# Late row transfers of an expert phase sent one at a time; weight preparation of the last combine moved later and partly to GpSimd

**Trace summary.** How to read it: one execution, slowest core, us unless ns; L and a number is a source line. 1 busy time by engine, 2 the same in 40 slices (tenths; PEclk the granted TensorE clock), 3 DMA queues, 4 the chain that set the end, 5 groups by cost and what they waited for, 6 DMA issues and landing times. The chain is left out here.

```text
span 2309.1 us, 53206 instructions
## 1 busy us (share of the span) xinstructions
PE 1926.2 (83%) x17062; PEld 1440.7 (62%) x17063; DVE 1641.8 (71%) x3124; ACT 1396.1 (60%) x3852; POOL 1295.1 (56%) x1120
## 2 busy tenths in 40 slices
PE   3477975664789448999999999967799999999996
PEld 1367862233688326777777777633477777777774
DVE  3756865766578457888887888634588787888883
ACT  2334542132355236878878788647578878888874
POOL 1555430034544108878787878500588787878771
PEclk8689995886999779999999999989799999999998
DMA  6132241012122501110111111000010111110011
GB/s 203 63 86 61 55 110 38 1 32 81 57 62 57 172 1 33 24 25 18 27 24 27 23 25 24 15 4 0 19 28 22 25 24 27 24 27 23 20 27 37
DMA packets 93852, 95.40 MB, mean 41 GB/s; under 512 B 15237, under 2 KB 71356, under 8 KB 93560
## 3 DMA queue, kind: packets, MB, share of 16 engines
q1 hardware_dynamic: 82392, 69.45, 11.9%
q0 software_dynamic: 10432, 22.06, 2.9%
q10 hardware_dynamic: 864, 1.84, 0.2%
HBM read 39.14 MB, written 26.89 MB: 29 GB/s over the span
## 5 line engine op out<-in xcount | busy, mean ns | idle before, releaser
L1861 POOL TENSOR_TENSOR mac_probs<-mac_probs,mac_prec 128x512 f32<-128x512 f32 x256 | 265.0, 1041 | 206.1 <-DVE mac_prec L1676 205.6
L1537 ACT ACTIVATE mac_probs<-banks,mac_nmax 128x128 f32<-128x128 f32 x1024 | 358.6, 385 | 0.2
L1633 DVE TENSOR_TENSOR route_pool<-banks,tables 128x1024 f32<-128x1024 f32 x256 | 300.9, 1216 | 34.7 <-ACT route_pool L1497 30.2
L1841 POOL TENSOR_TENSOR route_pool<-route_pool 128x1024 f32<-128x1024 f32 x128 | 303.1, 2368 | 38.4 <-DVE route_pool L1633 15.0
L1667 DVE TENSOR_REDUCE mac_nmax<-banks 128x4 f32<-128x512 f32 x256 | 164.9, 686 | 139.5 <-PE banks L1365 139.5
L1852 POOL TENSOR_TENSOR mac_qkn<-route_pool,mac_rc 128x1024 f32<-128x1024 f32 x128 | 243.7, 1904 | 16.8 <-issue 7.6
L1537 ACT ACTIVATION_READ_ACCUMULATOR mac_probs<-banks,mac_nmax 128x1 f32 x1024 | 231.6, 226 | 0.0
L56 PE MATMUL banks<-wqkv_h,mac_hh 128*128 128x512 f32 x384 | 179.2, 467 | 22.6 <-POOL mac_hl L1816 17.6
L501 POOL DMA_INDIRECT x_sorted<-route_pool,route_index x64 | 63.0, 985 | 200.7 <-ACT route_pool L389 174.1
L1547 ACT ACTIVATE mac_pts<-banks 128x512 f32<-128x512 f32 x256 | 147.0, 595 | 46.3 <-PE banks L1376 41.7
L1527 ACT ACTIVATE mac_kt<-banks 128x512 f32<-128x512 f32 x128 | 76.4, 597 | 152.7 <-PE banks L1339 152.4
(11 more groups left out here) (372 smaller groups left out, 5419.0 us busy)
## 6 DMA issues: line engine op xcount, KB each, us to landing
mac_v_even<-mac_v SPq DMA_DIRECT2D x224, 128.0 KB, 2.3
route_pool<-y_tokens SPq DMA_DIRECT2D x16, 512.0 KB, 6.2
moe0e_xs<-x_sorted SPq DMA_DIRECT2D x96, 72.0 KB
moe1e_xs<-x_sorted SPq DMA_DIRECT2D x96, 72.0 KB
x_sorted<-blank SPq DMA_DIRECT2D x2, 1224.0 KB, 13.3
x_sorted<-blank SPq DMA_DIRECT2D x32, 72.0 KB, 1.6
raw_w<-in_L_ffn_W POOLq DMA_DIRECT2D x4, 512.0 KB, 9.8
raw_w<-in_L_ffn_W POOLq DMA_DIRECT2D x8, 256.0 KB, 13.9
```

Source lines behind the costliest of these rows:

```text
L1537: e = act.activation(probs[:, r, p, :], m.ps[:, S + r, p * P:(p + 1) * P], ACT.Exp, bias=nmax[:, r, p:p + 1], accum_out=psum[:, r, p:p + 1])
L1633: turn = dve.tensor_tensor(turned[:, i, :, :].rearrange("q k (h s j) -> q k h s j", s=2, j=DH // 2), q[:, :, :, ::-1, :] if i else q, tabl ...
L1841: pool.tensor_tensor(sums[:], turned[:, 0, :, :], turned[:, 1, :, :], ALU.add).then_inc(added, 1)
L1861: pool.tensor_tensor(probs[:, r, :, :], probs[:, r, :, :], prec[:, r, :].unsqueeze(2).to_broadcast([P, HP, P]), ALU.mult).then_inc(shared[ ...
```

**Old kernel.**

| what | value |
|---|---|
| time, median of 3 | 2315.55 us (2315.47 to 2319.45) |
| the profiled execution's own time | 2311.21 us |
| its span | 2309.1 us |
| mean granted TensorE clock | 0.919 |
| busy: TensorE matmul, VectorE, ScalarE, GpSimd | 83%, 71%, 60%, 56% |
| software DMA queue (the scatters) | 10432 packets, 22.06 MB, 2.9% of 16 engines |

**Computes.**

```python
x = x + 0.5 * _L0_ffn_ref(_layernorm(x), w_gate, W1, b1, W2, b2)     # routed experts, first call
x = x + _L0_attn_ref(_layernorm(x), ...)
x = x + 0.5 * _L0_ffn_ref(_layernorm(x), w_gate, W1, b1, W2, b2)     # routed experts, second call
x = x + 0.5 * _L1_ffn_ref(_layernorm(x), wqkv, ..., w1, b1, w2, b2)  # two gated layers
x = x + _L1_attn_ref(_layernorm(x), W_q, W_k, W_v)
x = x + 0.5 * _L1_ffn_ref(_layernorm(x), wqkv, ..., w1, b1, w2, b2)

def _L0_ffn_ref(x, w_gate, W1, b1, W2, b2):
    gate = softmax(flat_x @ w_gate.T)                    # 8 experts
    topk_scores, topk_idx = jax.lax.top_k(gate, 2)
    cw = (one_hot(topk_idx, 8) * topk_scores[..., None]).sum(axis=1)
    h = gelu(einsum('td,edh->teh', flat_x, W1) + b1)
    y = einsum('teh,ehd->ted', h, W2) + b2
    return einsum('ted,te->td', y, cw).reshape(B, S, D)
```

**Change tried.** Two parts. In the experts phase (both calls) each late row scatter now waits until all row scatters before it have landed, and until the result scatter issued just ahead of it has landed; the wait for the first eight behind the burst goes into that. In the last combine the bias matmuls move from step 2 to step 6 of TensorE's loop; VectorE prepares layer 0 after step 8 of its loop instead of step 3; layer 1 and the masks, which VectorE prepared in steps 4 and 5, go to GpSimd.

```diff
--- before.py
+++ after.py
@@ -710,13 +710,14 @@
                     y_tokens[:, :], bass.IndirectOffsetOnAxis(ap=goal[:, q:q + 1], axis=0),
                     y[:, q % ROUND, :], None, bounds_check=PAIRS - 1, oob_is_err=False).then_inc(y_out[q % ROUND], 16)
 
-            ROWS_LEFT = TOP * TT * (NB - NH_SEQ)
+            LATE_ROWS = TOP * TT * (NB - NH_SEQ)
             for j in range(BURST * TOP):
                 send_x(j)
-            pool.wait_ge(scattered, 16 * BURST * TOP)
             for q in range(NTILE):
                 send_y(q)
-                if BURST * TOP + q < ROWS_LEFT:
+                if BURST * TOP + q < LATE_ROWS:
+                    pool.wait_ge(scattered, 16 * (BURST * TOP + q))
+                    pool.wait_ge(y_out[q % ROUND], 16 * (q // ROUND + 1))
                     send_x(BURST * TOP + q)
 
         @block.sync
@@ -1123,7 +1124,7 @@
         first_done, summed, turned, x_done = sem("first_done"), sem("summed"), sem("turned"), sem("x_done")
         raw_in = [sem(f"raw_in{l}") for l in range(2)]
         rest_in, rest2_in, extras_in = sem("rest_in"), sem("rest2_in"), sem("extras_in")
-        biased, steps, cleared = sem("biased"), sem("steps"), sem("cleared")
+        biased, steps, cleared = sem("biased"), [sem(f"steps{l}") for l in range(2)], sem("cleared")
         block = c.block()
         REST = 16 * (3 + 2 * 4)
 
@@ -1139,9 +1140,28 @@
                 sp.dma_start(w.b2[:], ins["b2_gated"][l]).then_inc(rest2_in, 16)
             sp.wait_ge(rest2_in, START + 32)
 
+        @block.gpsimd
+        def _(pool):
+            def weights(l):
+
+                w, raw, raw1 = ws[l], raws[:, l, :], raw1s[:, l, :]
+                pool.wait_ge(raw_in[l], START + 32)
+                pairs = [(raw, w.h[:].rearrange("p k t -> p (k t)"), w.l[:].rearrange("p k t -> p (k t)"))]
+                done = split_weights(pool, pairs, steps[l], START)
+                pool.wait_ge(rest_in, START + REST)
+                pool.tensor_tensor(w.tables[:], w.tables[:], scales[:, l, :, :].unsqueeze(1).to_broadcast([P, TT, 4, DH]),
+                                  ALU.mult).then_inc(steps[l], 1)
+                pool.wait_ge(biased, START + l + 1)
+                pool.tensor_scalar(raw1, raw1, lnw[:, l, 0:1], None, ALU.mult).then_inc(steps[l], 1)
+                pool.wait_ge(steps[l], done + 2)
+                split_weights(pool, [(raw1, w.w1h[:], w.w1l[:])], steps[l], done + 2)
+
+            weights(1)
+            pool.wait_ge(extras_in, START + 16)
+            pool.tensor_copy(m.masks[:], raw_masks[:])
+
         @block.vector
         def _(dve):
-            done = [START]
 
             def combine(n):
 
@@ -1168,16 +1188,19 @@
                 w, raw, raw1 = ws[l], raws[:, l, :], raw1s[:, l, :]
                 dve.wait_ge(raw_in[l], START + 32)
                 pairs = [(raw, w.h[:].rearrange("p k t -> p (k t)"), w.l[:].rearrange("p k t -> p (k t)"))]
-                done[0] = split_weights(dve, pairs, steps, done[0])
+                done = split_weights(dve, pairs, steps[l], START)
                 dve.wait_ge(rest_in, START + REST)
                 dve.tensor_tensor(w.tables[:], w.tables[:], scales[:, l, :, :].unsqueeze(1).to_broadcast([P, TT, 4, DH]),
-                                  ALU.mult).then_inc(steps, 1)
+                                  ALU.mult).then_inc(steps[l], 1)
                 dve.wait_ge(biased, START + l + 1)
-                dve.tensor_tensor(w.bias[:], m.ps[:, WB, l * 2 * MC:(l + 1) * 2 * MC], b1[:, l, :], ALU.add).then_inc(steps, 1)
-                dve.tensor_scalar(raw1, raw1, lnw[:, l, 0:1], None, ALU.mult).then_inc(steps, 1)
-                done[0] += 3
-                dve.wait_ge(steps, done[0])
-                done[0] = split_weights(dve, [(raw1, w.w1h[:], w.w1l[:])], steps, done[0])
+                dve.tensor_scalar(raw1, raw1, lnw[:, l, 0:1], None, ALU.mult).then_inc(steps[l], 1)
+                dve.wait_ge(steps[l], done + 2)
+                split_weights(dve, [(raw1, w.w1h[:], w.w1l[:])], steps[l], done + 2)
+
+            def bias(l):
+
+                dve.wait_ge(biased, START + l + 1)
+                dve.tensor_tensor(ws[l].bias[:], m.ps[:, WB, l * 2 * MC:(l + 1) * 2 * MC], b1[:, l, :], ALU.add)
 
             dve.memset(m.ps[:, WB, :4 * MC], 0.0).then_inc(cleared, 1)
             dve.memset(m.tiny[:], 2.0 ** -64)
@@ -1196,11 +1219,10 @@
                 if n >= 3:
                     b = n - 3
                     lns[b % WAYS].norm(dve, b // WAYS, m.u[:, b * T:(b + 1) * T])
-                if n in (3, 4):
-                    weights(n - 3)
-                if n == 5:
-                    dve.wait_ge(extras_in, START + 16)
-                    dve.tensor_copy(m.masks[:], raw_masks[:])
+                if n == NB:
+                    bias(0)
+                    bias(1)
+                    weights(0)
 
         @block.tensor
         def _(pe):
@@ -1224,7 +1246,7 @@
                     for t in range(TT):
                         tr = pe.transpose(m.ps[:, n % 2, t * P:(t + 1) * P], acc[:, n % 2, t, :], m.ident[:])
                     tr.then_inc(turned, 1)
-                if n == 2:
+                if n == 6:
                     bias(0)
                     bias(1)
                 if 1 <= n <= NB:
```

**After the run.** The kernel needs nearly the same time, 0.5% more.

The changed kernel takes 2328.59 us (median of 8, 2324.64 to 2333.49); the kernel before took 2317.01 us beside it (median of 8, 2315.36 to 2320.06). The ratio is 1.005, 95% interval 1.0037 to 1.0064: 0.5% slower. The span of the profiled execution grew from 2309.1 to 2325.9 us, and its mean granted TensorE clock fell from 0.919 to 0.907.

What follows compares the result with a forecast made beforehand. The prediction blamed engines standing in the last combine and stalls during alternating scatters in both experts calls: 2315.55 us less 19 for the combine and 20 for the experts, about 2276 us, range 2256 to 2301.

Steps and rivals of the forecast that it cites:

- The last combine, 19 us to be gained: Last combine: about 20 us of standing removed, 6 us of work moved away, some 7 us given back in later stalls.
- Serial sending stops the stalls of the compute engines: Experts calls: breaking runs of back-to-back scatters ends TensorE stalls of 18 us a call; 10 us a call counted.
- The price of a pair, 3.9 us: Experts phase: a serial pair takes 0.99 + 1.59 + 0.99 + 0.30 us, 93 us for 24 pairs.
- The loads from tile 40 on may then wait some microseconds: Experts phase: serial pairs might delay later tile loads by some microseconds, named as part of the price of serial sending.
- The way in which the forecast said it could turn out slower: Experts calls: landings about 3 us, 24 pairs 132 us, tile 40 some 18 us later, about 2333 us; chance of slower 0.04.

Runs made afterwards that it cites:

- one variant: The changed kernel with 16 row scatters ahead of the first result scatter in place of 8; 2305.96 us, ratio 0.9959.

**Why the prediction was wrong.**

The forecast was 2276 us (2256 to 2301), faster with a chance of 0.93. The kernel became 0.5% slower, 2328.6 us. Cause: in the two experts calls TensorE stands 36.8 and 35.1 us for loads that may not start before the last serial row scatter has landed. The late results cost more beside it: VectorE waits three times, 6.9 us in all, for a free result buffer around that gap's start, and ScalarE stands 6.7 and 6.4 us behind it while the piled-up results go out.

- **The last combine, 19 us to be gained: right.** The idea was that TensorE's 12.57 us wait for weights vanishes if the bias matmuls come later, and that GpSimd hides one layer's preparation. With this part alone the kernel is 21 us faster (ratio 0.9909, 0.9876 to 0.9941), and its phase is 19.1 us shorter in the trace. In the changed kernel the phase is 23.8 us shorter; part of the difference is the granted clock that the bias matmuls happened to find (2.46 us at 1.00, against 4.50 us at 0.52 with this part alone), which the forecast doesn't have.
- **Serial sending stops the stalls of the compute engines: right, and under-counted.** 18 us a call were on offer, 10 were counted. From the first to the 30th result of the first call it is now 66.3 us instead of 93.9, so 27.6 us were won. With the wait on the result scatter taken out of the changed kernel the stalls came back, 119 and 153 matmuls in 30 us where there had been 212 and 200.
- **The price of a pair, 3.9 us: too small.** It took the landing wait of 1.59 us from another phase, where one wait stands alone. Here two waits stand one behind the other and GpSimd is idle for 2.04 us: 4.3 us a pair, in the first call 107 us for 24 pairs (131.8 to 239.2 us) where 93 were counted (a few pairs took longer still). With the wait on the rows taken out the idle time was 1.54 us and the pair 3.8 us, close to the estimate.
- **"The loads from tile 40 on may then wait some microseconds": the step that failed.** This wait was never set against the clock. Tiles that no longer stall need about 2.2 us each, and TensorE was ready for tile 40's rows at 207.3 us, 75 us after the first result. 24 pairs at the estimated 3.9 us end 93 us after it, at about 225 us; from the last send to TensorE's start it is another 5.8 us (238.2 to 244.0). So the forecast's own price already gave 22 to 24 us of standing, more than the 18 us a call that it saw on offer; at the measured price it is 36.8 us. A gain upstream makes the same deadline come sooner, and both had to be put in one sum. The ring of 16 result buffers sets a second deadline by the same pairs, which the forecast doesn't name: a tile's result can't be written before the result 16 tiles ahead has landed, and from the 32nd on the results came about 4 us apart.

The deadline is shown, not only argued: with 16 row scatters ahead instead of eight, so that 16 pairs were left, TensorE's wait fell to 2.5 and 4.6 us; with the wait on the rows taken out, which made the pair 0.5 us shorter, it fell to 27.3 and 27.6 us; without the wait on the result scatter, where the tiles were slow again, it didn't occur, and the time was 2294.1 us, as with the old sending (2293.8 us). What this wait costs by itself is not shown: no run took it away and left the pairs, and by the pace of the last results the ring would then have held the tiles to the pace of the pairs.

The sum of the traces: experts 20.2 + 18.3 us longer, combine 23.8 us shorter, 14.7 us; the span grew by 16.8 us. The way in which the forecast said it could turn out slower (slow landings, tile 40 some 18 us late in each call, 2333 us) is nearly what happened: tile 40's result came 20.2 and 18.3 us later in its phase. That its number fits is in part luck. It took a pair of 5.5 us, where its own terms add up to 5.3 and 4.3 was measured, and it left out the 5.8 us from the last send to TensorE's start and the stand behind the gap. It was rated at 0.04, since the landing was taken for a cost that hides.

The gap also costs TensorE its clock: in the second call the granted clock is 0.50 of full speed (1.2 GHz) in 27 us without matmuls and 0.89 in the 30 us that begin 13 us later, with 167 matmuls for the usual 213. How much of the shortfall is the clock's no run separates.

What holds the other engines while GpSimd sends without a pause is open. The gap of 16 to 18 us in a run of 18 results, and its absence when every third was waited for, ties it to the run. In that run SyncE's register operations, even those that wait for nothing, slowed down as well: 7 of 14 took 0.70 us between 216 and 239 us, and none of the 79 behind it, where the median was 0.03 us. So it isn't only data that the engines lack, and not new code either, for the trace has no instruction transfer between 218.3 and 277.7 us. No run here tells whether GpSimd's issuing or the transfers in flight do this.

**What to carry to other kernels.**

When one engine's transfers are put in series, multiply the cycle (issue, landing and every wait between them) by their number and compare the end with the moment at which the consumer will want the last one, after counting the speed-up that the same change gives the consumer. If a queue falls behind meanwhile, look at what happens when it catches up: here ten, and in one variant eighteen, piled-up scatters went out in one run and held everything again. And look for every buffer that the same transfers set free: a ring can hold the consumer too. Last, two unrelated changes in one edit hide each other: one part gained 21 us, the other lost more.

**What the runs showed of the hardware.**

- Runs of indirect scatters from GpSimd, about 1.29 us apart, go with stops of VectorE and ScalarE: 15.7 and 18.1 us in the run of 18 results, with TensorE following for want of input. DMA engines were busy for 0.19 of that time. The Trainium skill, SBUF — State Buffer, section "Who interferes with whom", says that TensorE and ScalarE never wait on anyone at the shared port; if so, ScalarE's 18.1 us have another cause than that port, and no run here shows which.
- Where GpSimd has to stand for a landing, a second wait in a row makes the stand 0.50 us longer: 2.04 us with the waits for the rows and for the result, 1.54 us with the latter alone. The result had landed 1.27 us after its scatter's row in both, and the rows before that. A wait that is met when GpSimd reaches it cost nothing visible by itself: result scatters with two such waits in front followed a row scatter by 0.30 us, as row scatters with none follow each other.
- A scatter's row of 0.99 us isn't its landing, which came about 1.3 us later (the median of the changed kernel's result scatters); GpSimd, with that wait alone, went on 1.54 us after the row. The Trainium skill, Perfetto Trace Analysis, section "DMA Instruction — SWDGE (GPSIMD)", says so: the profiler's end is that of the descriptors, not of the data. The trace agrees.
- Weight work moved to GpSimd slows VectorE where both run at once, as the timeline of the last combine after shows:

```profile
833.30 3.43 POOL L111 TENSOR_TENSOR wqkv_l<-last_raw_qkv,wqkv_h 128x1536 fp32r<-128x1536 f32 x1
...
834.43 2.97 DVE L1172 TENSOR_SCALAR last_acc<-route_pool,route_share 128x128 f32<-128x128 f32 x4
```

Four operations that take 0.86 us together where GpSimd rests took 2.97 us beside GpSimd's, and ended 0.67 us behind its end. Another four took 1.55 us and ended 0.68 us behind GpSimd's next operation. The Trainium skill, SBUF — State Buffer, section "Who interferes with whom", says that VectorE's tensor_scalar in a two-port mode is blocked for the whole of a GpSimd instruction that came first; the 2.1 us lost here agree with that.
